# Every second piece of the mixing's weights is asked for by GpSimd's queue in place of SyncE's

## The diff under test

GpSimd gets a program in the spectrum's block. It asks for the odd pieces, under the same waits on s_mm, with the same buffers and the same semaphores; SP keeps the even pieces and everything else. At the start of the block GpSimd asks for pieces 1 and 3 without a wait.

```diff
--- before.py
+++ after.py
@@ -1165,18 +1165,26 @@
                 sp.dma_start(xin[0][:, 1024 * i:1024 * i + 1024], x1[0, :, 1024 * i:1024 * i + 1024]).then_inc(s_first[i], 16)
             sp.dma_start(xin[0][:, PIX // 2:], x1[0, :, PIX // 2:]).then_inc(s_x[0][1], 16)
             load(1)
-            for u in range(4):
+            for u in (0, 2):
                 sp.dma_start(pool4[:, u, :], wspec[0, u]).then_inc(s_w[u], 16)
             for b in range(2, B):
                 sp.wait_ge(s_xp, NCH * (b - 1))
                 sp.wait_ge(s_bn, NCH * (b - 1))
                 load(b)
-            for n in range(4, NU * KY):
+            for n in range(4, NU * KY, 2):
                 sp.wait_ge(s_mm, n - 3)
                 sp.dma_start(pool4[:, n % 4, :], wspec[n // NU, n % NU]).then_inc(s_w[n % 4], 16)
             for u in range(4):
                 sp.wait_ge(s_mm, NU * KY - 3 + u)
                 sp.dma_start(pool4[:, u, :], x1[u // 2, :, PIX // 2 * (u % 2):PIX // 2 * (u % 2 + 1)]).then_inc(s_xr[u // 2][u % 2], 16)
+
+        @block.gpsimd
+        def _(pool):
+            for u in (1, 3):
+                pool.dma_start(pool4[:, u, :], wspec[0, u]).then_inc(s_w[u], 16)
+            for n in range(5, NU * KY, 2):
+                pool.wait_ge(s_mm, n - 3)
+                pool.dma_start(pool4[:, n % 4, :], wspec[n // NU, n % NU]).then_inc(s_w[n % 4], 16)
 
         @block.scalar
         def _(act):
```

## The computation

```python
xf = jnp.fft.rfft2(x, norm='forward')
top = jnp.einsum('bixy,ioxy->boxy', xf[:, :, :hm0, :hm1], w1)      # hm0 = hm1 = 32, w1, w2 complex
bot = jnp.einsum('bixy,ioxy->boxy', xf[:, :, -hm0:, :hm1], w2)
out_fft = out_fft.at[:, :, :hm0, :hm1].set(top)
out_fft = out_fft.at[:, :, -hm0:, :hm1].set(bot)
return jnp.fft.irfft2(out_fft, s=(h, w), norm='forward')

x = x + _L0_conv_ref(_gn(x), L0_conv_offset_w, L0_conv_offset_b, L0_conv_weight)
x = x + _L1_conv_ref(_gn(x), L1_conv_w1_real, L1_conv_w1_imag, L1_conv_w2_real, L1_conv_w2_imag)
```

## Baseline

| | us |
|---|---|
| median of 3 | 2226.78 (2222.96 to 2227.33) |
| profiled execution, its own time | 2223.14 |
| its span in the profile | 2221.0 |
| PE busy | 1999.6 (90% of the span) |
| DVE busy | 1348.9 (61%) |
| ACT busy | 887.6 (40%) |
| POOL busy | 131.1 (6%) |
| DMA queue q1 (SP's requests) | 463.52 MB, 59.5% of the 16 engines' span |
| DMA queue q0 (GpSimd's requests) | 16.78 MB, 1.8% |

### Profiler output for the unedited kernel

The page is one execution under the profiler, slowest core; times in us unless marked ns, Lnnn a source line. Parts: engine busy times, 40 slices in busy tenths (PEclk is TensorE's granted clock), DMA queues, the critical chain, the costliest instruction groups (busy, mean ns, idle before and its releaser), DMA issues. The chain is left out here.

```text
span 2221.0 us, 66836 instructions
## 1 busy us (share of the span) xinstructions
PE 1999.6 (90%) x28053; PEld 1560.8 (70%) x28053; DVE 1348.9 (61%) x2064; ACT 887.6 (40%) x1685; POOL 131.1 (6%) x99
## 2 busy tenths in 40 slices
PE   4799999999999999999999997988887888787798
PEld 1577677677676777676776776976666666666688
DVE  4787687687687687786776862764334343434334
ACT  2454544544544543544644542622222222222243
POOL 3110010100010000010010000000000000000000
PEclk9899999999999999999999998989999999999999
DMA  6254354355254254363343333559999999999988
GB/s 206 77 170 115 93 157 129 84 153 141 71 162 134 71 171 123 82 174 109 102 120 101 88 100 135 232 198 419 416 412 419 414 413 416 417 414 415 413 332 331
DMA packets 122648, 484.65 MB, mean 218 GB/s; under 512 B 14064, under 2 KB 48112, under 8 KB 73200
## 3 DMA queue, kind: packets, MB, share of 16 engines
q1 hardware_dynamic: 120048, 463.52, 59.5%
q0 software_dynamic: 2304, 16.78, 1.8%
HBM read 429.65 MB, written 50.59 MB: 216 GB/s over the span
## 5 line engine op out<-in xcount | busy, mean ns | idle before, releaser
L361 ACT ACTIVATE samp<-turn_ps 128x512 f32<-128x512 f32 x624 | 347.6, 597 | 256.9 <-PE turn_ps L697 256.5
L526 DVE TENSOR_TENSOR outer<-rowh,near 128x768 f32<-128x768 f32 (+1 forms) x464 | 376.7, 872 | 115.2 <-PE turn_ps L697 115.2
L1331 PE MATMUL l_ps<-pool,xin 128*16 128x128 f32 x8192 | 277.6, 277 | 126.4 <-DMA pool<-wspec 120.2
L697 PEld LDWEIGHTS turn_ps<-table_ident,outer 128*128 128x128 f32 x2496 | 286.8, 142 | 148.1 <-issue 109.4
L650 PE MATMUL v_ps<-samp,patch 64*64 64x144 f32 x9248 | 331.5, 286 | 25.6 <-DVE val L493 14.9
L697 PE MATMUL turn_ps<-table_ident,outer 128*128 128x128 f32 x2496 | 343.8, 277 | 7.7 <-ACT samp L361 7.4
L336 ACT ACTIVATE val<-v_ps 128x432 f32<-128x432 f32 (+1 forms) x408 | 203.3, 504 | 367.6 <-PE v_ps L650 363.9
L650 PEld LDWEIGHTS v_ps<-samp,patch 64*64 64x64 f32 x9248 | 278.3, 134 | 82.5 <-issue 79.7
L1331 PEld LDWEIGHTS l_ps<-pool,xin 128*16 128x16 f32 x8192 | 204.9, 97 | 180.6 <-DMA pool<-wspec 150.9
L1243 DVE COPY xin<-l_ps 128x512 f32<-128x512 f32 x128 | 88.6, 692 | 366.9 <-PE l_ps L1331 283.7
L493 DVE COPY val<-v_ps 128x432 f32<-128x432 f32 (+1 forms) x384 | 218.0, 581 | 90.5 <-PE v_ps L650 75.0
(11 more groups left out here) (107 smaller groups left out, 1952.1 us busy)
## 6 DMA issues: line engine op xcount, KB each, us to landing
pool<-wspec SPq DMA_DIRECT2D x256, 1024.0 KB, 8.7
patch<-xn_scratch SPq DMA_DIRECT2D x288, 256.0 KB, 4.5
xn<-xq SPq DMA_DIRECT2D x64, 256.0 KB, 4.8
band<-x SPq DMA_DIRECT2D x64, 256.0 KB, 2.7
xn_scratch<-stage SPq DMA_DIRECT2D x64, 256.0 KB, 4.9
x_scratch<-band SPq DMA_DIRECT2D x64, 256.0 KB, 4.7
xin<-x_scratch SPq DMA_DIRECT2D x15, 1024.0 KB, 7.1
xraw<-x SPq DMA_DIRECT2D x7, 2048.0 KB, 8.5
```

What stands on the lines that cost most here:

```text
L361: act.activation(samp[:, :, 4 * k:4 * k + 4, 2 * (k % 3):2 * (k % 3) + W], turn_ps[bank(i, k)][:].rearrange("p (g r c) -> p g r c", g=DG, ...
L526: return dve.tensor_tensor(dst, rows[:, :, :, None].to_broadcast([128, n, WIN, WIN]), cols[:, :, None, :].to_broadcast([128, n, WIN, WIN]) ...
L697: ins = pe.transpose(turn_ps[bank(i, k)][:, 256 * g + 128 * j:256 * g + 128 * j + 128], src, ident[:])
L1331: ins = pe.matmul(m_ps[n % 2][32 * j:32 * j + 2 * B, q * C:(q + 1) * C], xs[n % 2][:, k, (1 - r) * B:(3 - r) * B], wt[:, k % (NB // 2), r, :],
```

## Timing with the edit

Change in run time: +1.7%.

The change makes the kernel slower: 2265.36 us median (2250.48 to 2270.03, 6 runs) against 2227.06 us (2222.96 to 2230.20, 6 runs), ratio 1.0174, 95% interval 1.0157 to 1.0191. The profiled execution's span goes from 2221.0 to 2265.0 us, +44.0.

The account below looks back on a forecast made before the run. The prediction took DMA transfers to bound the mixing, with PE's waits as what is left over. It summed 0 for the mixing and +1.3 us at the start to 2228 us, between 2207 and 2248.

Parts of the forecast that it names:

- the transfers set the time in the mixing: Mixing, 1552 to 2112 us: sixteen DMA engines always busy at 413 to 416 GB/s; change removes no byte, so 0 us.
- The rival named for the other side: Mixing: two queues keep the engines fuller, 426 to 433 GB/s against 415; 3% of 640 us, 2207 us; faster 0.22.
- GpSimd's requests have no price of their own, as long as the engines have work in hand: Mixing: GpSimd's request takes 531 ns, off the path while the engines have a backlog; no price per packet.
- the backlog holds: Mixing: a pair takes 5.06 us to bring and about 4.1 us of PE, so engines stay supplied; 0 us.
- its way to a slower kernel: Mixing: paired landings let the engines run dry now and then, 2% of the mixing, 2240 us; slower 0.35.
- about 3.4 of the 4 buffers are in flight at any time: Mixing: a piece takes 2.53 us of all engines and 8.7 us from issue to landing, hence 3.4 buffers in flight.
- The start: Start of the block: pieces 1 and 3, asked for ahead of the image halves, delay the first 0.5 MB; +1.3 us.

## Looking back

### Why the prediction was wrong

The prediction was 2228 us (2207 to 2248), no change in the mixing; measured were 2265.4 us. The main cause is that neighbouring pieces lie in two queues that share the sixteen engines: pieces come unevenly, PE's longest wait for one grew from 1.8 to 4.5 us, buffers come free late, and the mixing took 688.3 us in place of 648.1.

**That the transfers set the time in the mixing was right.** Before the change the sixteen DMA engines were at a share of 1.00 to 1.01 and 413 to 416 GB/s in the mixing. In the profiled spans 40 of the 44 us that the change adds lie in the mixing, and the 13.3 MB that came in less from 1552 to 2112 us are worth 32 us at 415 GB/s. The rival named for the other side, that two queues would keep the engines fuller than one, didn't occur: the best windows of 80 us have 416 GB/s with two queues as with one.

**That GpSimd's requests have no price of their own, as long as the engines have work in hand, was nearly right.** With all pieces from the fifth on asked for by GpSimd, in order, the kernel took 2227.89 us against 2222.59, ratio 1.0024 (1.0014 to 1.0033), with packets of 283 ns against 282. With the odd pieces asked for by ACT in place of GpSimd it still took 2254.5 us, ratio 1.0139.

**The step that failed is "the backlog holds"**, that is, that the pieces asked for ahead of PE keep the engines busy although neighbouring pieces now share them. For this the sum had 0 us. It was argued from means: two neighbouring pieces take 5.06 us to bring and 4.1 us of PE's time. The mean leaves room, the single moments don't. In one queue pieces landed 2.46 to 3.20 us apart (middle 90%) and never more than 3.46; with alternate pieces in two queues 1.24 to 4.34 us, and up to 7.51. The order itself held, but for one piece of 208. In the trace PE waited 4.53 us for one piece with the engines at 425 GB/s, and in that wait GpSimd's queue, which held the piece, moved 1.00 MB and SP's 0.95 MB. Fifteen of the piece's sixteen parts were there 3.2 us before the last. From the time that the wait began no buffer came free for 6.4 us, and the engines fell to 184 GB/s for 4 us. Over 560 us the queues' share fell from 100.1% to 97.0%, and the mean packet grew from 282 to 289 and 291 ns, because more packets were long ones (733 of 464 ns or more in place of 254); the median of an 8 KB packet stayed at 309 ns.

Three comparisons carry this. Alternate pieces in two queues lost time with either second queue (2265.4 us against 2227.1 with GpSimd, 2254.5 against 2222.6 with ACT). All pieces from the fifth on in GpSimd's queue alone lost 5.3 us. And two queues that hold the same pieces in the same order, half of each piece's columns in each, took 2255.3 us, where the same halves in one queue took 2252.8 us: 31.3 and 30.1 us over their own runs of the kernel before. So neither the queue's owner nor two queues at work is the cause, but which pieces they hold; the last comparison was made with packets of 4 KB alone.

The prediction had this path as its way to a slower kernel, paired landings that let the engines run dry now and then, at 2% of the mixing and 2240 us. The path was the right one, at a third of its size: the mixing took 40 us more, 6%.

The Trainium skill, page "DMA: Bandwidth & Descriptors", section "Queues, rings and completion order", says that each DMA engine takes turns between the queues that have work for it, a packet at a time. By that rule two neighbouring pieces share each engine, and an engine that is behind brings parts of a later piece before it ends the one that PE waits for. The trace agrees, with packets of 8 KB as the profile counts them: from 1872.5 to 1873.1 us a single engine was at work (share 0.06), and its packets started every 0.31 us in SP's and GpSimd's queue in turn. Why one engine comes to be behind the others isn't shown.

**How thin the backlog was stood in no sum.** The prediction read that about 3.4 of the 4 buffers are in flight at any time, and asked nothing of the rest. With three buffers in one queue, in order, the kernel took 2332.4 us against 2222.7, ratio 1.0508, and the engines' share fell to 0.95. A kernel that loses 110 us by one buffer has none to spare for uneven landings.

**The clock wasn't in the sum.** In the seven windows of 80 us from 1552 to 2112 us the granted clock was 1.00 but for two windows at 0.98 before the change; after it, it was 1.00, 0.94, 0.98, 0.89, 0.88, 1.00 and 0.96. Taken as time at 1.2 GHz in place of 2.4, 2 x (1 - clock) x 80 us, that is 6 us before and 56 us after. After the 4.5 us wait the clock was 0.50 for 4 us, and 32 matmuls took 1.91 us in place of 1.07, just when the engines were about to run out of free buffers. How much of the loss is the clock and how much the uneven landings isn't settled. With half of the mixing's multiplications left out, the kernel in which SP asks for the first four pieces took 2256.1 us in place of 2271.9; its longest wait was 4.5 us in place of 4.0, and its clock over these 560 us was 0.88 in place of 0.96. So a lower clock went with a faster kernel there, and the clock alone doesn't set the loss.

**The start was forecast at +1.3 us.** In the profile the mixing began 3.7 us later, 2.2 of it in PE's waits for the first images (14.5 us against 12.3). With the first four pieces asked for by SP again the mixing began at 1474.1 us in place of 1476.0, but that kernel took 2271.9 us, no less than the changed one; the scatter of a mixing with two queues is larger than this term.

### What to carry to other kernels

In a stage bound by transfers with few buffers (four here), keep one ordered stream in one queue: alternate pieces in two queues share the engines, so pieces come unevenly (here +1.4 to +2.4%), while moving the whole stream to the other queue cost 0.24%. Don't judge a backlog by mean times; look at the longest waits, at how evenly pieces land, and at what a buffer fewer would do. Parts of every piece in both queues were no way out here: half of the columns in each queue took 2255.3 us, no less than ACT's 2254.5 with every second piece, since the smaller packets cost 30 us.

### What the runs showed of the hardware

- Transfers over 64 partitions filled the engines at a low rate: with halves by partitions (0 to 63 in one queue, 64 to 127 in the other) the window from 1872 to 1952 us had 259 GB/s at a DMA share of 1.00, and the mean packet took 401 ns from 1552 to 2112 us; halves by columns over 128 partitions had 404 GB/s in that window. The Trainium skill, page "SBUF — State Buffer", section "Door 1: The DMA port swizzle", says that a range of 64 partitions reaches 8 of the 16 ports; the run agrees that such transfers are slow, and with both halves in flight at once it got 62% of the rate of whole pieces (259 of 415 GB/s). Why the two halves together stay below the full rate isn't shown.
- Packets of 4 KB in place of 8 KB cost 30 us in 268 MB: 2252.8 against 2222.7 us, ratio 1.0130, in one queue and in the same order.
- Engines that run out of work show in the packets' mean time too: 308 ns with three buffers, 289 and 291 ns with alternate pieces in two queues, 282 ns with a queue that never ran dry. The median of an 8 KB packet was 309 ns in all three, and 1532, 733 and 254 packets took 464 ns or more. So a longer mean packet isn't by itself a sign of a slower engine.
- Engines don't end a piece together. The last of a piece's sixteen parts came up to 3.2 us behind the fifteenth with alternate pieces in two queues, and at most 0.96 us in the kernel before (1552 to 2112 us).
